# Score order at the start and a moved normalization at the end of a sandwich transformer block

## The chip, the cores and the metric

One core of a Trainium2 chip runs the kernel; the metric is the device time of one execution in microseconds, and the median over runs is compared. A profile is one further execution, recorded by the hardware profiler. Engines are called PE (TensorE), DVE (VectorE), ACT (ScalarE), POOL (GpSimd) and SP (SyncE, which here only issues DMAs).

## The reference

x has 16 batches of 512 tokens with 128 channels. Two sublayers, each with a LayerNorm before and after it:

```python
x = x + layernorm(attention(layernorm(x)))   # 16 heads of 8, fenwick mask, softmax, W_proj
x = x + layernorm(ffn(layernorm(x)))
# ffn(z): z_prev is z moved by one token
r   = sigmoid((mu_r * z + (1 - mu_r) * z_prev) @ W_r.T)
k   = (mu_k * z + (1 - mu_k) * z_prev) @ W_k.T
out = r * (square(relu(k)) @ W_v.T)
```

The mask leaves each token at most 10 source tokens, itself and those 1, 2, 4, ..., 256 back, so attention is done offset by offset, without a full score matrix.

## The kernel before

Batches are worked in eight pairs; s = 0 and 1 are the two batches of a pair. A token t sits on partition t // 4 with j = t % 4, so a tile of one batch is 128 x 4 x 128. For each pair the stages are: LayerNorm of x, transposes on PE, keys, queries and values on PE; products of q and k for the ten offsets (DVE, at the start also POOL) in three chunks of four, four and two offsets, `QK_CHUNKS`; scores (PE sums the products over each head); softmax; probabilities transposed, times values (DVE and POOL), summed on PE; projection, LayerNorm, x1; then the FFN and the last LayerNorm.

Each engine has its own program, written by hand, and runs it strictly in order; engines meet by semaphores alone. The order is `begin()` (first pair, start of the second), a loop whose `slot` works on three pairs at once at different stages, and `end()` (rest of the seventh and eighth pairs, named `seventh` and `eighth`). The change touches `begin` on PE and `end` on all engines.

What the steps of the prediction name, with lines of before:

- `copy_queries(s)` (L974) computes the first pair's queries a second time, into ff_ps; ACT copies them to SBUF (`keep_queries`, L762, tile attT), where POOL can read them, and POOL forms the products of one chunk of each batch (`first_score_products`, L387: chunk 2 of batch 0, chunk 1 of batch 1). DVE forms the others (`score_products`, L591).
- `transpose_ffn_weights` (L980) also writes ff_ps and so waits for both copies of the queries (`q_kept`); ACT then scales the FFN weights (L752 to L757).
- `scores(pair, s, chunk, rank)` (L1013) waits for DVE's count `qk_ready[s]` to reach rank, or for POOL's `qk_pool` where rank is 0. Scores of both batches are summed into sc_ps; after the last chunk, DVE subtracts the maximum (L599, L602).
- `keep_clock(free, n)` (L968): n matmuls into an unused place, fillers that compute nothing that is used.
- `residual1` (DVE, L642): x1 = x + LayerNorm. `variance2` (ACT, L854): variance of x1 by Square with an accumulator; its mean is that of x, as the LayerNorm added has mean zero. `coef2` (POOL, L393, L396): reciprocal root and shift. `normalize_x1` (ACT, L767, tile xn2) and its transpose (PE, L1060), copied to xe (ACT, L816).
- `ffn_keys` (L1073 to L1078): for batch 0 of a pair, the mix with the previous token is done by two weight matrices, wk_cur and wk_prev, that hold mu_k and 1 - mu_k. For batch 1, ACT makes a scaled copy of the transposed x1 (`scaled_x1`, L822, xm1), DVE mixes (`mix`, L631, xk1), and PE needs one matmul with wk_t. `ffn_gate` (L1066, L1067) uses weight matrices for both batches.
- `relu_squared` (ACT, L831, L833), `ffn_values` (PE, L1085, into ff_ps), `gate_tanh` (ACT, L827), `gate` (DVE, L668: u from th and ff_ps), `statistics_u` (DVE, L561, L564), and for the last pair `last_subtract_mean` (L651), POOL's `last_scale4`, and `last_residual2` (L660, tile o_sb), behind which SP stores the batch. `residual2` (POOL, L434) is the same for other pairs.
- `variance3` (ACT, L845): variance of the projection, behind PE's L1054.

Of the kernel before, what the change touches and what calls it, by code (L numbers as in the profile page):

```python
# [10 lines left out]
NJ = T // P  # L11
# [47 lines left out]
def attention_ffn_block(nc, x, W_qkv, b_qkv, W_proj, b_proj, W_r, W_k, W_v, mu_r, mu_k, out):  # L59
# [7 lines left out]
    with ctx:  # L67
# [82 lines left out]
        pool_const, wT_ps = sem("pool_const"), sem("wT_ps")  # L150
        bp_step, mu_ready = sem("bp_step"), sem("mu_ready")
        ident_step = sem("ident_step")
        un_last, out_last = sem("un_last"), sem("out_last")
        q_copied, q_kept, qk_pool = sem("q_copied"), sem("q_kept"), sem("qk_pool")
        veps_ready = {n: sem(f"{n}_veps_ready") for n in LN}
# [16 lines left out]
        x1_ready = sem("x1_ready")  # L172
# [120 lines left out]
        def _(pool):  # L293
# [96 lines left out]
            def coef2(pair, s):  # L390
# [5 lines left out]
                nc.gpsimd.tensor_tensor(shift["ln2"][:, s, :], negm1[par][:, s, :], rstd["ln2"][:, s, :], ALU.mult)\  # L396
                  .then_inc(coef_ready["ln2"], 1)

            def coef3(pair, s):
                pool.wait_ge(var_ready["ln3"], nth(pair, s))  # L400
                nc.gpsimd.tensor_tensor(rstd["ln3"][:, s, :], var["ln3"][:, s, :], minus_half[:, s, :], ALU.pow)\  # L401
                  .then_inc(coef_ready["ln3"], 1)
# [59 lines left out]
            def end():  # L462
                coef3(seventh, 1)
                coef2(seventh, 1)
                normalize_probabilities(eighth, 0)
                normalize_probabilities(eighth, 1)
                value_products(eighth, 0, 2)
                value_products(eighth, 0, 0)
                value_products(eighth, 0, 1)
                value_products(eighth, 1, 0)  # L470
                value_products(eighth, 1, 1)
                value_products(eighth, 1, 2)
                coef4(seventh, 0)
                coef3(eighth, 0)
                coef2(eighth, 0)
                coef3(eighth, 1)
                residual2(seventh, 0)
                coef2(eighth, 1)
                coef4(seventh, 1)
                last_scale4(0)  # L480
                residual2(seventh, 1)
                last_scale4(1)
# [4 lines left out]
        def _(dve):  # L487
# [148 lines left out]
            def residual1(pair, s):  # L636
# [6 lines left out]
                                                          x_res[par][:, s, j, :], ALU.mult, ALU.add)  # L643
                last.then_inc(x1_ready, 1)

            def last_subtract_mean(s):

                dve.wait_ge(mv_ready["ln4"], nth(eighth, s))
                dve.wait_ge(out_ready, nth(seventh, s))
                for j in range(NJ):  # L650
                    last = nc.vector.tensor_scalar(un[s][:, j, :], u[s][:, j, :], mv["ln4"][:, s, j, 0:1], None, ALU.subtract)  # L651
                last.then_inc(un_last, 1)
# [47 lines left out]
            def end():  # L700
# [22 lines left out]
                value_products_moved(1, 3)  # L723
                value_products(eighth, 1, 1)
                residual1(eighth, 0)
                gate(seventh, 1)
                statistics_u(seventh, 1)
                residual1(eighth, 1)
                gate(eighth, 0)
                mix(eighth)  # L730
                statistics_u(eighth, 0)
                last_subtract_mean(0)
                last_residual2(0)
# [8 lines left out]
        def _(act):  # L742
# [192 lines left out]
            def end():  # L935
# [7 lines left out]
                relu_squared(seventh, 1)  # L943
                normalize_ffn(seventh, 0)
                attention_out(eighth, 1)
                variance2(eighth, 0)
                variance3(eighth, 1)
                normalize_x1(eighth, 0)
                transposed_x1(eighth, 0)
                variance2(eighth, 1)  # L950
                relu_squared(eighth, 0)
                normalize_x1(eighth, 1)
                gate_tanh(eighth, 0)
                transposed_x1(eighth, 1)
                scaled_x1(eighth)
                normalize_ffn(seventh, 1)
                gate_tanh(eighth, 1)
                relu_squared(eighth, 1)

            schedule(act, begin, slot, end)  # L960

# [1 line left out]
        def _(pe):  # L963
# [91 lines left out]
                last.then_inc(y_ps, 1)  # L1055

            def transpose_x1(pair, s):
                pe.wait_ge(xn2_ready, nth(pair, s))
                for j in range(NJ):
                    last = nc.tensor.transpose(at_ps[s][:, pos(j), :], xn2[s][:, j, :], ident)  # L1060
                last.then_inc(xn2T_ps, 1)
# [6 lines left out]
                last.then_inc(r_ps, 1)  # L1068

            def ffn_keys(pair, s):  # L1070
                if s:
                    pe.wait_ge(xk_ready, pairs(pair))
                    nc.tensor.matmul(ff_ps[:, :, :], wk_t[:, :], xk1[:, :], start=True, stop=True).then_inc(kk_ps, 1)  # L1073
                    return
# [13 lines left out]
            def begin():  # L1088
# [10 lines left out]
                copy_queries(0)  # L1099
                keep_clock(free, 2)  # L1100
                keys(first, 1)
                queries(first, 1)
                copy_queries(1)
                transpose_ffn_weights()
                keep_clock(free, 3)
                pe.wait_ge(k_ready, nth(first, 1))
                values(first, 0)
                keep_clock(free, 5)
                pe.wait_ge(pool_const, 7)
                scores(first, 0, 2, 0)  # L1110
                scores(first, 0, 0, 3)
                scores(first, 0, 1, 1)
                pe.wait_ge(v_ready, nth(first, 0))
                values(first, 1)
                scores(first, 1, 0, 1)
# [94 lines left out]
            def end():  # L1210
# [41 lines left out]
                ffn_values(eighth, 0)  # L1252
                transpose_x1(eighth, 1)
                keep_clock(free, 2)
                pe.wait_ge(th_ready, nth(eighth, 0))
                ffn_gate(eighth, 1)
                pe.wait_ge(u_ready, nth(eighth, 0))
                ffn_keys(eighth, 1)
                keep_clock(free, 5)
                ffn_values(eighth, 1)  # L1260

            schedule(pe, begin, slot, end)
# [22 lines left out]
```

## Time and profile before

| | us |
|---|---|
| runs, median of 3 | 313.38 |
| lowest, highest | 313.33, 313.40 |
| profiled execution | 313.47 |
| its span | 311.7 |
| PE busy | 289.0 (93%) |
| DVE busy | 272.1 (87%) |
| POOL busy | 224.2 (72%) |
| ACT busy | 218.8 (70%) |

The span reaches from the first to the last instruction or transfer of the profile. A row of the timeline is start, duration, engine, line and operation, `out<-in`, the shapes and how many instructions it merges; in brackets is the idle time before them with the releaser. A row of the chain of waits is start, duration and what the chain ran through: the chain is followed back from the last instruction, at each step to what released it or to the instruction before it on its engine. Matmul instructions in 32-bit floats appear twice in the profile.

### The profile page before, as it was taken

Reading aid. Unit: us, or ns where it says so; the run is one execution under the profiler, and the core shown is the slowest. Engines: PE = TensorE matmul, PEld = TensorE weight load, DVE = VectorE, ACT = ScalarE, POOL = GpSimd, SP = SyncE. Lnnn points to the kernel's source line nnn. Section 1 sums busy time; section 2 is a strip of 40 time slices with the busy share of each in tenths; the row PEclk is TensorE's granted clock in tenths of the full one; section 3 lists DMA queues with packets and bytes.
Section 4 is the critical chain, followed back from the end, with each engine's and each line's share of the span. In section 5 each row is a group of like instructions: output and inputs, shape, how many; then the busy total and the mean of one; then the engine's idle time right before and its main releaser. Section 6 shows DMA issues by size and latency. Waiting matters only on the chain.

```text
span 311.7 us, 6646 instructions
## 1 busy us (share of the span) xinstructions
PE 289.0 (93%) x2213; PEld 225.5 (72%) x2213; DVE 272.1 (87%) x743; ACT 218.8 (70%) x610; POOL 224.2 (72%) x330
## 2 busy tenths in 40 slices
PE   7789999899998999899989999899989999999980
PEld 7456796488857795688749785789658884898770
DVE  5895999989998999989998999899998989697165
ACT  1341725986889679985898678966998578829870
POOL 5363595489966998499857997599839995484631
PEclk9999999999999999999999999999999999999996
DMA  6120030000130003100310013000110011000003
GB/s 168 72 99 1 2 135 3 0 1 2 74 130 0 4 7 130 67 0 0 135 67 0 0 67 124 11 0 0 67 67 0 0 67 67 2 0 2 2 1 135
DMA packets 7218, 13.33 MB, mean 43 GB/s; under 512 B 1312, under 2 KB 2080, under 8 KB 7200
## 3 DMA queue, kind: packets, MB, share of 16 engines
q1 hardware_dynamic: 5216, 8.85, 8.1%
q10 hardware_dynamic: 1984, 4.26, 3.7%
q8 instruction: 9, 0.15, 0.2%
q14 instruction: 9, 0.07, 0.1%
HBM read 4.72 MB, written 4.19 MB: 29 GB/s over the span
## 4 chain that ended last, share of the span: by engine, by line
PE 57%; ACT 29%; DVE 5%; POOL 4%; issue 2%; DMA 1%; DVEq 0%; POOLq 0%; ACTq 0%
PE at_ps L1029 21%; ACT yn L845 5%; ACT xn L854 5%; PE xk_ps L991 5%; ACT xn L767 4%; PE ff_ps L1085 4%; PE q_ps L997 4%; PE sc_ps L1022 4%; ACT un L767 3%; ACT prob L801 3%; PE at_ps L968 3%; PE xk_ps L1002 3%; POOL ln_rstd L401 3%; PE xk_ps L986 2%; PE at_ps L1054 2%; DVE x L642 2%
## 5 line engine op out<-in xcount | busy, mean ns | idle before, releaser
L241 POOL TENSOR_TENSOR pv<-probT,v_sb 128x512 f32<-128x512 f32 (+3 forms) x118 | 98.1, 873 | 6.0 <-ACT probT L805 5.8
L591 DVE SCALAR_TENSOR_TENSOR qk<-q_ps,b_col,k_sb 128x256 f32<-128x256 f32 (+6 forms) x178 | 95.0, 609 | 2.3 <-PE q_ps L997 0.8
L1029 PEld LDWEIGHTS at_ps<-ident,pv 128*128 128x128 f32 x640 | 72.5, 141 | 18.2 <-issue 14.2
L1029 PE MATMUL at_ps<-ident,pv 128*128 128x128 f32 x640 | 79.3, 273 | 0.1
L231 DVE TENSOR_TENSOR pv<-sc_ps,v_sb 128x512 f32<-128x512 f32 (+3 forms) x74 | 43.2, 647 | 0.0
L393 POOL TENSOR_TENSOR ln_rstd<-ln_var,minus_half 128x4 f32<-128x4 f32 x16 | 16.1, 1009 | 33.2 <-ACT xn L854 33.2
L1013 PE MATMUL sc_ps<-qk,head_sum 128*32 128x512 f32 (+1 forms) x384 | 37.8, 526 | 0.0
L420 POOL TENSOR_TENSOR prob<-prob,inv 128x640 f32<-128x640 f32 x16 | 20.5, 1291 | 16.1 <-DVE inv L611 16.1
L854 ACT ACTIVATE xn<-x,negm_c 128x128 f32<-128x128 f32 x64 | 24.9, 391 | 6.9 <-DVE x L642 6.9
L330 POOL TENSOR_TENSOR ln_rstd<-ln_veps,minus_half 128x4 f32<-128x4 f32 (+1 forms) x23 | 27.7, 1204 | 1.8
L845 ACT ACTIVATE yn<-at_ps,eps_share 128x128 f32<-128x128 f32 x64 | 22.6, 364 | 8.8 <-PE at_ps L1054 8.8
L767 ACT ACTIVATE xn<-x,ln_shift,ln_rstd 128x128 f32<-128x128 f32 x64 | 26.2, 485 | 0.0
L1066 PE MATMUL xk_ps<-wr_cur,xe 128*128 128x128 f32 x128 | 24.8, 275 | 0.3 <-ACT xe L816 0.3
L1067 PE MATMUL xk_ps<-wr_prev,xe 128*128 128x128 f32 x128 | 24.7, 275 | 0.0
L790 ACT ACTIVATE k_sb<-xk_ps,b_col 128x512 f32<-128x512 f32 x16 | 11.0, 688 | 18.2 <-PE xk_ps L991 18.2
L767 ACT ACTIVATE xn<-x_sb,ln_shift,ln_rstd 128x128 f32<-128x128 f32 x56 | 23.0, 482 | 0.3 <-POOL ln_shift L341 0.2
L767 ACT ACTIVATE un<-u,ln_shift,ln_rstd 128x128 f32<-128x128 f32 x56 | 23.0, 490 | 0.0
L668 DVE SCALAR_TENSOR_TENSOR u<-th,ff_ps 128x512 f32<-128x512 f32 x16 | 10.9, 682 | 12.9 <-PE ff_ps L1085 6.6
L642 DVE SCALAR_TENSOR_TENSOR x<-at_ps,ln_rstd,x_res 128x128 f32<-128x128 f32 x64 | 17.9, 342 | 4.8 <-POOL ln_rstd L401 4.8
L1013 PEld LDWEIGHTS sc_ps<-qk,head_sum 128*32 128x32 f32 x384 | 10.2, 109 | 15.4 <-issue 10.8
L838 ACT ACTIVATE attT<-at_ps,b_col 128x512 f32<-128x512 f32 x16 | 11.0, 688 | 14.4 <-PE at_ps L1029 14.4
L1066 PEld LDWEIGHTS xk_ps<-wr_cur,xe 128*128 128x128 f32 x128 | 20.1, 192 | 0.9 <-issue 0.5
(116 smaller groups left out, 605.2 us busy)
## 6 DMA issues: line engine op xcount, KB each, us to landing
x_sb<-in_L_attn_x SPq DMA_DIRECT2D x16, 256.0 KB, 3.0
x_res<-x_sb ACTq DMA_DIRECT2D x8, 512.0 KB, 2.9
out<-o_sb SPq DMA_DIRECT2D x7, 512.0 KB, 2.8
out<-o_sb SPq DMA_DIRECT2D x2, 256.0 KB, 2.3
w_qkv<-in_L_attn_W_qkv SPq DMA_DIRECT2D x1, 192.0 KB, 4.5
w_proj<-in_L_attn_W_proj SPq DMA_DIRECT2D x1, 64.0 KB, 4.8
bp_all<-in_L_attn_b_proj ACTq DMA_DIRECT2D x1, 64.0 KB, 5.6
w_ffn<-in_L_ffn_W_r SPq DMA_DIRECT2D x1, 64.0 KB, 4.5
```

Of the source, the lines that this page charges most:

```text
L231: done = nc.vector.tensor_tensor(pv[s][:, n, js:js + blocks, :].rearrange("p j (h d) -> p j h d", d=DH), sc_ps[:, w, :].rearrange("p (j s ...
L241: last = nc.gpsimd.tensor_tensor(pv[s][:, n, js:js + blocks, :].rearrange("p j (h d) -> p (j h) d", d=DH), probT[s][:, w, jt * H:(jt + blo ...
L330: return nc.gpsimd.tensor_tensor(rstd[n][:, at, :], veps[n][:, at, :], minus_half[:, at, :], ALU.pow)
L591: last = nc.vector.scalar_tensor_tensor(qk[s][:, n, jt, pt], source[:, jt, pt], b_col[:, 0:1], k_sb[s][:, js, ps], ALU.add, ALU.mult)
L642: last = nc.vector.scalar_tensor_tensor(x1[par][s][:, j, :], at_ps[s][:, j, :], rstd["ln3"][:, s, j:j + 1], x_res[par][:, s, j, :], ALU.mu ...
L767: last = nc.scalar.activation(dst[s][:, j, :], src(j), ACT.Identity, bias=shift[n][:, s, j:j + 1], scale=rstd[n][:, s, j:j + 1])
L845: last = nc.scalar.activation(yn[s][:, j, :], at_ps[s][:, j, :], ACT.Square, scale=C ** -0.5, bias=eps_share[:, :], accum_out=var["ln3"][: ...
L854: last = nc.scalar.activation(xn2[s][:, j, :], x1[par][s][:, j, :], ACT.Square, scale=C ** -0.5, bias=negm1_c[par][:, s, j:j + 1], accum_o ...
L1013: done = nc.tensor.matmul(sc_ps[32 * j:32 * j + 32, offsets, :], head_sum[:, s, :], qk[s][:, offsets, j, :], start=(s == 0), stop=(s == 1) ...
L1029: done = nc.tensor.matmul(at_ps[s][:, jt, :], pv[s][:, m, js, :], ident2[:, P - a:2 * P - a], start=opens and jt == 0, stop=closes and jt ...
L1066: nc.tensor.matmul(xk_ps[:, j, :], cur(s, j), wr_cur[:, :], start=True, stop=False)
L1067: last = nc.tensor.matmul(xk_ps[:, j, :], prev(s, j), wr_prev[:, :], start=False, stop=True)
```

## The change

PE's `begin`: the copy of the second batch's queries goes ahead of the queries themselves, values and scores of batch 0 follow at once, in the order chunk 1, 2, 0, the transposes of the FFN weights come behind them, and eight fillers are gone. For the last pair: the statistics of x1 are taken on DVE by BN instructions (`last_statistics_x1`) instead of on ACT by `variance2`; POOL adds epsilon and forms the coefficients (`last_coef2`); batch 1's normalize is on DVE (`last_normalize_x1`); its keys come from weight matrices, so `scaled_x1` and `mix` are gone there; its keys are ahead of its gate on PE and ACT, and five fillers are gone.

```diff
 POOL
+            def last_coef2(s):
+                at = slice(s, s + 1)
+                pool.wait_ge(mv2_last, s + 1)
+                nc.gpsimd.tensor_tensor(veps["ln2"][:, at, :], mv["ln1"][:, at, :, 1], eps_col[:, at, :], ALU.add).then_inc(veps_ready["ln2"], 1)
+                pool.wait_ge(veps_ready["ln2"], s + 1)
+                nc.gpsimd.tensor_tensor(rstd["ln2"][:, at, :], veps["ln2"][:, at, :], minus_half[:, at, :], ALU.pow)\
+                  .then_inc(rstd_ready["ln2"], 1)
+                pool.wait_ge(rstd_ready["ln2"], nth(eighth, s))
+                nc.gpsimd.tensor_tensor(shift["ln2"][:, at, :], negm1[1][:, at, :], rstd["ln2"][:, at, :], ALU.mult)\
+                  .then_inc(coef_ready["ln2"], 1)
                 coef3(eighth, 0)
-                coef2(eighth, 0)
+                last_coef2(0)
                 coef3(eighth, 1)
                 residual2(seventh, 0)
-                coef2(eighth, 1)
+                last_coef2(1)
                 coef4(seventh, 1)
 DVE
+            def last_statistics_x1(s):
+                dve.wait_ge(x1_ready, nth(eighth, s))
+                for j in range(NJ):
+                    last = nc.vector.bn_stats(stat["ln1"][:, s, j, :], x1[1][s][:, j, :])
+                dve.drain()
+                for j in range(NJ):
+                    last = nc.vector.bn_aggr(mv["ln1"][:, s, j, :], stat["ln1"][:, s, j, :])
+                last.then_inc(mv2_last, 1)
+            def last_normalize_x1():
+                dve.wait_ge(coef_ready["ln2"], nth(eighth, 1))
+                dve.wait_ge(xe_ready, nth(seventh, 1))
+                for j in range(NJ):
+                    last = nc.vector.tensor_scalar(xn2[1][:, j, :], x1[1][1][:, j, :], rstd["ln2"][:, 1, j:j + 1],
+                                                   shift["ln2"][:, 1, j:j + 1], ALU.mult, ALU.add)
+                last.then_inc(xn2_last, 1)
                 residual1(eighth, 0)
+                last_statistics_x1(0)
                 gate(seventh, 1)
                 statistics_u(seventh, 1)
                 residual1(eighth, 1)
+                last_statistics_x1(1)
+                last_normalize_x1()
                 gate(eighth, 0)
-                mix(eighth)
                 statistics_u(eighth, 0)
 ACT
                 attention_out(eighth, 1)
-                variance2(eighth, 0)
                 variance3(eighth, 1)
                 normalize_x1(eighth, 0)
                 transposed_x1(eighth, 0)
-                variance2(eighth, 1)
                 relu_squared(eighth, 0)
-                normalize_x1(eighth, 1)
                 gate_tanh(eighth, 0)
                 transposed_x1(eighth, 1)
-                scaled_x1(eighth)
                 normalize_ffn(seventh, 1)
+                relu_squared(eighth, 1)
                 gate_tanh(eighth, 1)
-                relu_squared(eighth, 1)
 PE
             def transpose_x1(pair, s):
-                pe.wait_ge(xn2_ready, nth(pair, s))
+                if s and pair is eighth:
+                    pe.wait_ge(xn2_last, 1)
+                else:
+                    pe.wait_ge(xn2_ready, nth(pair, s))
             def ffn_keys(pair, s):
-                if s:
+                if s and pair is not eighth:
                 keys(first, 1)
+                copy_queries(1)
                 queries(first, 1)
-                copy_queries(1)
-                transpose_ffn_weights()
-                keep_clock(free, 3)
                 pe.wait_ge(k_ready, nth(first, 1))
                 values(first, 0)
-                keep_clock(free, 5)
                 pe.wait_ge(pool_const, 7)
+                scores(first, 0, 1, 1)
                 scores(first, 0, 2, 0)
                 scores(first, 0, 0, 3)
-                scores(first, 0, 1, 1)
+                transpose_ffn_weights()
                 pe.wait_ge(v_ready, nth(first, 0))
...
                 transpose_x1(eighth, 1)
                 keep_clock(free, 2)
+                pe.wait_ge(u_ready, nth(eighth, 0))
+                ffn_keys(eighth, 1)
                 pe.wait_ge(th_ready, nth(eighth, 0))
                 ffn_gate(eighth, 1)
-                pe.wait_ge(u_ready, nth(eighth, 0))
-                ffn_keys(eighth, 1)
-                keep_clock(free, 5)
                 ffn_values(eighth, 1)
```

PE in `begin`, from the keys of the second batch to its last scores, before (32x256 is a chunk of two offsets, 32x512 one of four; ff_ps from xnT1 is the copy of the queries, at_ps1 from ident2 the fillers):

```order
L991 MATMUL xk_ps<-xnT1,w_qkv 128x512
L997 MATMUL at_ps0<-xnT1,w_qkv 128x512
L974 MATMUL ff_ps<-xnT1,w_qkv 128x512
L980 MATMUL ff_ps<-ident2,w_ffn 128x128 x3
L968 MATMUL at_ps1<-ident2 128x128 x3
L1002 MATMUL xk_ps<-w_qkv,xnT0 128x128 x4
L968 MATMUL at_ps1<-ident2 128x128 x5
L1013 MATMUL sc_ps<-qk0,head_sum 32x256 x4
L1013 MATMUL sc_ps<-qk0,head_sum 32x512 x8
L1002 MATMUL xk_ps<-w_qkv,xnT1 128x128 x4
L1013 MATMUL sc_ps<-qk1,head_sum 32x512 x4
```

And the same stretch now:

```order
L1021 MATMUL xk_ps<-xnT1,w_qkv 128x512
L1004 MATMUL ff_ps<-xnT1,w_qkv 128x512
L1027 MATMUL at_ps0<-xnT1,w_qkv 128x512
L1032 MATMUL xk_ps<-w_qkv,xnT0 128x128 x4
L1043 MATMUL sc_ps<-qk0,head_sum 32x512 x4
L1043 MATMUL sc_ps<-qk0,head_sum 32x256 x4
L1043 MATMUL sc_ps<-qk0,head_sum 32x512 x4
L1010 MATMUL ff_ps<-ident2,w_ffn 128x128 x3
L1032 MATMUL xk_ps<-w_qkv,xnT1 128x128 x4
L1043 MATMUL sc_ps<-qk1,head_sum 32x512 x4
```

The two kinds of queries changed places, the weight transposes moved behind the three chunks of batch 0, and the fillers between are gone.

DVE in `end`, from x1 of the last pair's batch 0 to the statistics of its first u, before (x1_10 and x1_11 are x1 of batches 0 and 1, u1 at first that of the seventh pair):

```order
L642 SCALAR_TENSOR_TENSOR x1_10<-at_ps0,ln3_rstd,x_res1 128x128 x4
L668 SCALAR_TENSOR_TENSOR u1<-th1,ff_ps 128x512
L561 BN_STATS ln4_stat<-u1 128x6 x4
L564 BN_AGGR ln4_mv<-ln4_stat 128x2 x4
L642 SCALAR_TENSOR_TENSOR x1_11<-at_ps1,ln3_rstd,x_res1 128x128 x4
L668 SCALAR_TENSOR_TENSOR u0<-th0,ff_ps 128x512
L631 SCALAR_TENSOR_TENSOR xk1<-xe1,mu_col,xm1 128x128 x2
L631 SCALAR_TENSOR_TENSOR xk1<-xe1,mu_col,xm1 128x256
L561 BN_STATS ln4_stat<-u0 128x6 x4
```

And now:

```order
L655 SCALAR_TENSOR_TENSOR x1_10<-at_ps0,ln3_rstd,x_res1 128x128 x4
L663 BN_STATS ln1_stat<-x1_10 128x6 x4
L666 BN_AGGR ln1_mv<-ln1_stat 128x2 x4
L700 SCALAR_TENSOR_TENSOR u1<-th1,ff_ps 128x512
L574 BN_STATS ln4_stat<-u1 128x6 x4
L577 BN_AGGR ln4_mv<-ln4_stat 128x2 x4
L655 SCALAR_TENSOR_TENSOR x1_11<-at_ps1,ln3_rstd,x_res1 128x128 x4
L663 BN_STATS ln1_stat<-x1_11 128x6 x4
L666 BN_AGGR ln1_mv<-ln1_stat 128x2 x4
L674 TENSOR_SCALAR xn2_1<-x1_11,ln2_rstd,ln2_shift 128x128 x4
L700 SCALAR_TENSOR_TENSOR u0<-th0,ff_ps 128x512
L574 BN_STATS ln4_stat<-u0 128x6 x4
```

Two groups of statistics and one normalize came into DVE's queue ahead of the gate of batch 0 (u0), and the mix behind that gate is gone.

## Rows read from the trace of the kernel before

**Rows 1.** Chain of waits at the start: start, duration, what it ran through.

```profile
16.92 0.87 PE ff_ps L974 x2
...
18.64 0.52 PE ff_ps L980 x3
...
19.83 0.89 PE xk_ps L1002 x8
...
21.84 2.29 PE sc_ps L1013 x24
24.13 1.09 PE xk_ps L1002 x8
25.22 2.29 PE sc_ps L1013 x24
```

**Rows 2.** Timeline at the start, ACT, POOL and DVE.

```profile
17.81 0.69 ACT L762 ACTIVATE attT<-ff_ps,b_col 128x512 f32<-128x512 f32 x1 [1.03 <-PE ff_ps L974]
18.58 4.56 POOL L387 TENSOR_TENSOR qk<-attT,k_sb 128x504 f32<-128x504 f32 x4 [2.42 <-ACT attT L762]
...
18.88 3.88 DVE L591 SCALAR_TENSOR_TENSOR qk<-at_ps,b_col,k_sb 128x512 f32<-128x512 f32 x8
...
27.57 0.82 DVE L599 TENSOR_REDUCE mx<-sc_ps 128x64 f32<-128x640 f32 x1 [3.58 <-PE sc_ps L1013]
```

**Rows 3.** Timeline at the end, closing residual, last values and last gate.

```profile
302.52 2.08 DVE L660 SCALAR_TENSOR_TENSOR o_sb<-un,ln_rstd,x 128x128 f32<-128x128 f32 x4 [0.56 <-DVE un L651]
...
302.53 1.16 PE L1085 MATMUL ff_ps<-wv_t,kact 128*128 128x128 f32 x8 [0.23 <-ACT kact L833]
...
304.53 0.67 DVE L668 SCALAR_TENSOR_TENSOR u<-th,ff_ps 128x512 f32<-128x512 f32 x1
```

**Rows 4.** Timeline at the end, around x1 of the last pair.

```profile
286.04 0.69 DVE L668 SCALAR_TENSOR_TENSOR u<-th,ff_ps 128x512 f32<-128x512 f32 x1 [1.13 <-PE ff_ps L1085]
...
286.20 1.05 PE L1054 MATMUL at_ps<-wp_c,attT 128*128 128x128 f32 x8
...
287.37 0.35 ACT L845 ACTIVATE yn<-at_ps,eps_share 128x128 f32<-128x128 f32 x1
...
287.70 0.38 DVE L564 BATCH_NORM_AGGREGATE ln_mv<-ln_stat 128x2 f32<-128x6 f32 x4
...
289.97 1.12 DVE L642 SCALAR_TENSOR_TENSOR x<-at_ps,ln_rstd,x_res 128x128 f32<-128x128 f32 x4 [1.89 <-POOL ln_rstd L401]
...
293.46 1.02 POOL L393 TENSOR_TENSOR ln_rstd<-ln_var,minus_half 128x4 f32<-128x4 f32 x1 [2.29 <-ACT xn L854]
```

**Rows 5.** Timeline at the start, DVE's normalize of x.

```profile
9.26 1.11 DVE L530 TENSOR_SCALAR xn<-x_sb,ln_rstd,ln_shift 128x128 f32<-128x128 f32 x4 [0.54 <-POOL ln_shift L353]
```

**Rows 6.** Timeline at the end, the FFN of the last pair.

```profile
292.00 1.10 PE L1076 MATMUL ff_ps<-xe,wk_cur 128*128 128x512 f32 x2 [0.33 <-ACT xe L816]
...
295.60 1.06 PE L1085 MATMUL ff_ps<-wv_t,kact 128*128 128x128 f32 x8
...
296.86 0.66 PE L1060 MATMUL at_ps<-ident,xn 128*128 128x128 f32 x4 [0.21 <-ACT xn L767]
...
297.56 0.60 ACT L816 ACTIVATE xe<-at_ps 128x512 f32<-128x512 f32 x1 [0.27 <-PE at_ps L1060]
...
298.62 1.64 ACT L767 ACTIVATE un<-u,ln_shift,ln_rstd 128x128 f32<-128x128 f32 x4
...
299.70 0.86 DVE L561 BATCH_NORM_STATS2 ln_stat<-u 128x6 f32<-128x128 f32 x4
...
300.16 1.02 PE L1073 MATMUL ff_ps<-xk,wk_t 128*128 128x512 f32 x2
```

**Rows 7.** Busy by stretch (PE, PEld, DVE, ACT, POOL, clock, DMA); fillers' durations, ns.

```profile
18.00:20.00 2.00, 1.36 (x12) 1.39 (x13) 2.00 (x4) 0.50 (x1) 1.42 (x2) 1.00 0.66 254
...
L968 PE MATMUL at_ps<-ident x5: 421/422/579, 1.8 to 2.8; 128*128 128x128 f32 x5
...
L968 PE MATMUL at_ps<-ident x21: 275/275/275, 27.8 to 30.0; 128*128 128x128 f32 x21
```

More of the change, by code:

```diff
@@ L152, in attention_ffn_block @@
         ident_step = sem("ident_step")
+        mv2_last, xn2_last = sem("mv2_last"), sem("xn2_last")
         un_last, out_last = sem("un_last"), sem("out_last")
```

## The prediction

> **What bounds the kernel now.** I read the chain of waits first. It is followed back from the last store without a break to the first load of x: the loop between start and end is one chain of handshakes among the engines, so a microsecond taken out of the start shifts all that follows, unless something tied to absolute time takes its place. Then I read the two places that the diff touches, at the start and at the end. All times below are microseconds of the profiled execution of before.
>
> At the start, TensorE (PE) is the chain from 16.92 to 27.51. Its queries of the second batch and their copy end at 17.79; the copy goes through ScalarE (ACT, 17.81 to 18.50) before PE may transpose the FFN weights at 18.64, three fillers and the values of batch 0 follow, five more fillers, and only then the six score chunks [rows 1, 2]. VectorE (DVE) waits 3.58 for the last of them and starts its maximum at 27.57; so it is free at 23.99 [rows 2]. PE is late, and part of what it does meanwhile is filler.
>
> At the end, the last pair passes once through normalize, transpose, two FFN matmuls, and the closing LayerNorm. What decides there is DVE's last gate (u of batch 1), at 304.53. Its matmuls begin at 302.53 and take 1.16, so they are done at 303.69, but DVE is inside the closing residual of batch 0 (302.52, four instructions in 2.08) [rows 3]. From the gate on, nothing in the diff differs.
>
> **The start, part by part.** Copy and queries of the second batch change places; each is the same two passes (0.87 for the one in the chain), so both still end at 17.79, and the copy now ends at 16.92. The weight transposes move behind the scores of batch 0, so PE no longer waits for ACT between 17.79 and 18.64: 0.85 gone. Three and five fillers go: 0.67 and 1.12. The rest is the same work in another order: 17.79 + 0.89 (values 0) + 2.29 (three chunks) + 0.52 (transposes) + 1.09 (values 1) + 2.29 = 24.87, against 21.84 to 27.51 for the same scores before [rows 1]. **Gain 2.64.** Joins between groups could cost some tenths more than these rows show; I take 2.3 to 2.65 as its bounds.
>
> That holds if every chunk's products are there when PE reaches it. Batch 0: chunk 1 is first in DVE's queue and chunk 2 first in POOL's, which has it done before batch 1's products; chunk 0 is done when DVE goes on to batch 1 at 18.88, and PE, at 18.68 with the first, reaches it at about 20.1. Batch 1: DVE's eight products run from 18.88 to 22.76 [rows 2] and do not move, since they wait for DVE itself and the swapped queries are there at 17.79. PE reaches the first chunk at 22.58 and the second at about 23.5, after DVE's 22.76. POOL's four products took 4.56 from 18.58, behind ACT's copy [rows 2]. ACT sat idle 1.03 before that copy, so it follows the earlier matmul by 0.87: POOL runs 17.71 to 22.27, and PE wants them at about 24.1. ACT's six weight copies now follow the transposes at 21.5; they used idle time before and do so now. DVE is free at 23.99, 0.9 ahead of the new 24.87, so the maximum starts at 24.9 and everything behind it moves by 2.6. The x loads and DVE's statistics of the second pair do not move and are ahead of their users.
>
> **The end, part by part.** The changed pieces are placed on the clock of before, without the shift.
> - ACT loses variance2 of batch 0, 1.5 of work ahead of variance3 of batch 1. That is worth far less, because variance3 waits for PE's projection, 286.20 to 287.25, and began at 287.37 [rows 4]: I take 0.06, bounds 0 and 0.1. On DVE the statistics of batch 0 go into the 1.13 that DVE idled ahead of the seventh pair's gate at 286.04, from 284.91 on. The same instructions on u, four BN statistics and four aggregates, ran from the end of that gate, 286.73, to 288.08: 1.35 [rows 4]. So they end at 286.26 and push the seventh pair's gate and statistics back by 0.2 to 0.3, which POOL uses only after 294. POOL's coefficients are one power of 1.02 [rows 4] and two small instructions, with their handshakes some 0.3 each: 1.65, an estimate; ready at 287.95, ahead of ACT, which is free at 288.8. So normalize, transpose and keys of batch 0 go as before.
> - Batch 1's x1 began at 289.97 and took 1.12 [rows 4]; now 289.91 to 291.03. Statistics on DVE: 292.38. POOL: 294.05 (its queue holds one seventh residual ahead, that of batch 0, whose inputs are long there). Normalize on DVE is not in this trace at that place; the same operation and shape took 1.11 at the start [rows 5], and two-input work of that shape 2.08 with POOL beside it [rows 3]. I take 1.1, as the form is the same, to 295.2, with 296.2 as the late bound. Before, ACT had it ready when PE began at 296.86 [rows 6].
> - PE is in order and reaches the transposes behind the values of batch 0, which took 1.06 from 295.60 [rows 6], less 0.06. So they start at 296.5, even at the late bound: only 0.36 of the earlier normalize counts. Transposes 0.66, ACT's copy 0.60 with 0.03 ahead [rows 6]: xe is ready at 297.8.
> - Scaled copy on ACT and mix on DVE fall away; the keys are formed by weight matrices as batch 0's are. For batch 0, keys and gate together run from 292.00 to the values at 295.60: 3.60 [rows 6]. With some 0.1 from copy to matmul, 297.9 + 3.60 = 301.5. ACT squares the keys meanwhile: before, from their matmul's end at 301.18 to the values at 302.53, 1.35 [rows 3, 6]; now from about 299.9, halfway, to 301.25. The normalize of the seventh pair, 1.64 [rows 6], stands ahead of it on ACT, to 299.4. The five fillers ahead of the last values go; PE has its gate matmuls there now.
> - Values of batch 1: 301.5 plus 1.06 to 1.16: 302.6; DVE's gate at 302.7. DVE must be free by then. Gate 0 follows values 0 (296.7, taking 0.67), with no mix behind it. Before, statistics 0 began at 299.70 and the closing residual, behind subtraction and POOL's scale, at 302.52, 2.82 later [rows 3, 6]; now 297.4 + 2.82 = 300.2, plus 2.08 (I keep the slow value, as POOL's last seventh residual comes beside it again) = 302.3. Free, by 0.4.
>
> **Gain 304.53 - 302.7 = 1.83**, bounds 1.2 and 2.1. Sum: 2.64 + 1.83 = 4.47. The profiled execution took 313.47 in all; 313.47 - 4.47 = **309.0**. The median of the runs is 0.09 lower than that execution, which I leave inside the range.
>
> **The fillers and the clock.** The granted clock of PE is 1.00 (2.4 GHz) from 18 to 20, where PE idled up to 18.64 [rows 7]. The change has one idle stretch fewer there than before. The Trainium skill ("TensorE: Matmul & The Clock Gate", Part 1) says that "the default state is throttled, and activity releases the throttle", which speaks against taking fillers out; by that rule, were it to bite here, the time is that of the third rival, and by the row it is 309.0. The trace agrees with the row's side as far as it goes.
>
> **Rivals.**
> 1. The end's gain is lost on DVE: with x1's statistics and a normalize added, DVE's closing residual of batch 0 ends after 302.7, or the transposes wait for the new normalize beyond 296.5. Slack is 0.4 and 1.3; 1.83 or more of lateness beyond it leaves the start alone: 313.47 - 2.64 = 310.8. For it: the residual's 2.08 [rows 3] shows how DVE can lose time beside POOL. Against: the mix leaves the same queue.
> 2. The start's gain is lost: POOL's products for batch 1, now earlier beside DVE, stretch as DVE's residual did (2.08 against the 1.11 of the nearest form, 1.87 times): 17.71 + 8.5 = 26.2, where PE wants them at 24.1; 2.1 of 2.64 goes, 311.1. If nothing of it passes through the loop, 311.6. Against: these products already ran beside DVE's from 18.88 on [rows 2].
> 3. Slower: PE's clock falls to 1.2 GHz where eight fillers went. The first fillers of the program took 421 ns, like ones later 275, 1.53 times [rows 7]. From 16.92 to 24.87, and then 7.3 of fillers and transposes that decide together with DVE, ACT and POOL, 15.3 of work would grow by 8.1: 313.47 - 4.47 + 8.1 = 317.1. It decides from about 8.4 of PE work at that level. Against: the clock's row.
>
> **How the numbers follow.** Forecast 0.84, rival 1 0.06, rival 2 0.05 (both still faster), the change doing nothing that shows 0.02, rival 3 0.03. About 0.2% (0.6) is what a measurement of this kernel can tell from no change: faster 0.95, same 0.02, slower 0.03. Range: the bounds of the gains, 2.65 + 2.1 and 2.3 + 1.2, give 308.7 to 310.0; 0.2 below for the median and small joins, and up to rival 1: 308.5 to 310.8.
>
> **What would show it.** The maximum starts at about 24.9 with DVE's idle before it near 0.9; PE has no idle between 16.1 and 24.9, clock 1.00. The loop is as long as before. In the end, counted from the end of the loop, DVE's new normalize ends over 1 ahead of PE's transposes, the last values follow the gate matmuls with no filler, and DVE waits some 0.4 for them before the last gate; from there to the end as before. Wrong if the scores of batch 1 wait for POOL or DVE, if variance3 starts much before 287.25, or if the last gate starts when a DVE instruction ends.

## The result, and the profile after

The changed kernel took **308.35 us** (median of 4 runs, 308.29 to 308.42), the kernel before 313.37 beside it (4 runs, 313.33 to 313.40): ratio 0.9841, 95% interval 0.9828 to 0.9853, 5.02 us less. The forecast was 309.0 with a range of 308.5 to 310.8: the direction and both places are right, and the gain is larger than forecast, by more than the range allows (by 0.15). The profiled execution took 308.42, against the profiled 313.47 of before.

The head of the page after; PE and ACT are busy for less time, DVE for 2.8 us more, and PE's granted clock is at its upper level (2.4 GHz) up to the last slice:

```profile
span 306.7 us, 6591 instructions
...
PE 284.1 (93%) x2178; PEld 222.8 (73%) x2193; DVE 274.9 (90%) x760; ACT 213.8 (70%) x589; POOL 224.3 (73%) x332
...
PEclk9999999999999999999999999999999999999997
```

The chain of waits at the start of the kernel after (start, duration, what it ran through), to be read against [rows 1]:

```profile
16.86 0.86 PE at_ps L1027 x2
17.72 0.89 PE xk_ps L1032 x8
18.61 2.29 PE sc_ps L1043 x24
20.90 0.48 PE ff_ps L1010 x3
21.38 0.89 PE xk_ps L1032 x8
22.27 2.29 PE sc_ps L1043 x24
24.56 5.78 PE at_ps L998 x50
```

It is PE without a gap. Queries and copy of the second batch end at 17.72, the last score at 24.56: 6.84, where before it was 17.79 to 27.51, 9.72. **The start gave 2.88**; the forecast was 2.64. Row by row, the second values (21.38) took 0.89, where I had put 1.09, and the transposes (20.90) 0.48 for 0.52. The other engines there, from the timeline:

```profile
16.90 0.69 ACT L796 ACTIVATE attT<-ff_ps,b_col 128x512 f32<-128x512 f32 x1 [0.17 <-PE ff_ps L1004]
17.67 4.56 POOL L388 TENSOR_TENSOR qk<-attT,k_sb 128x504 f32<-128x504 f32 x4 [1.57 <-ACT attT L796]
...
18.83 3.87 DVE L604 SCALAR_TENSOR_TENSOR qk<-at_ps,b_col,k_sb 128x512 f32<-128x512 f32 x8
...
24.62 0.82 DVE L612 TENSOR_REDUCE mx<-sc_ps 128x64 f32<-128x640 f32 x1 [0.69 <-PE sc_ps L1043]
```

POOL's products run 0.91 earlier and are as long as before (4.56), DVE's stay in place [rows 2], and DVE's idle before the maximum fell from 3.58 to 0.69. DVE's products, which end at 22.70, were nearly too late: PE's weight load (PEld) for the second chunk of batch 1 waited for them, 0.40 where such loads otherwise wait 0.30, though the scores took 2.29 as before:

```profile
22.75 0.13 PEld L1043 LDWEIGHTS sc_ps<-qk,head_sum 128*32 128x32 f32 x4 [0.40 <-DVE qk L604]
```

The maximum moved by 2.95, and the shift passed through the loop whole: batch 0's residual, which before came from 283.78 on, starts at 280.76, 3.02 earlier.

The end, from the timeline of the kernel after, against [rows 3, 4, 6]:

```profile
280.76 1.13 DVE L655 SCALAR_TENSOR_TENSOR x<-at_ps,ln_rstd,x_res 128x128 f32<-128x128 f32 x4 [0.56 <-POOL ln_rstd L414]
...
284.29 0.37 ACT L879 ACTIVATE yn<-at_ps,eps_share 128x128 f32<-128x128 f32 x1 [1.37 <-PE at_ps L1084]
...
284.70 0.20 POOL L409 TENSOR_TENSOR ln_shift<-negm,ln_rstd 128x4 f32<-128x4 f32 x1
...
285.67 1.65 ACT L801 ACTIVATE xn<-x,ln_shift,ln_rstd 128x128 f32<-128x128 f32 x4
...
291.08 1.13 DVE L674 TENSOR_SCALAR xn<-x,ln_rstd,ln_shift 128x128 f32<-128x128 f32 x4 [1.69 <-POOL ln_shift L409]
...
292.41 1.06 PE L1118 MATMUL ff_ps<-wv_t,kact 128*128 128x128 f32 x8
293.30 0.60 PE L1093 MATMUL at_ps<-ident,xn 128*128 128x128 f32 x4
...
294.68 1.10 PE L1109 MATMUL ff_ps<-xe,wk_cur 128*128 128x512 f32 x2 [0.33 <-ACT xe L850]
...
297.13 2.09 DVE L692 SCALAR_TENSOR_TENSOR o_sb<-un,ln_rstd,x 128x128 f32<-128x128 f32 x4 [0.56 <-DVE un L683]
298.27 1.06 PE L1118 MATMUL ff_ps<-wv_t,kact 128*128 128x128 f32 x8
...
299.45 0.69 DVE L700 SCALAR_TENSOR_TENSOR u<-th,ff_ps 128x512 f32<-128x512 f32 x1 [0.23 <-PE ff_ps L1118]
```

The new normalize on DVE ends at 292.21, and PE comes to its transposes at 293.30, behind the values of batch 0. Keys and gate take 294.68 to 298.27, 3.59. The closing residual ends at 299.22, so DVE waits 0.23 for PE before the last gate. From batch 0's residual to that gate it is 18.69 (280.76 to 299.45), before 20.75 (283.78 to 304.53): **the end gave 2.06**; the forecast was 1.83. I call this the distance below.

One pair of rows of before bears on the difference; it did not stand ahead of the prediction. The timeline of the kernel before, batch 0's normalize of x1 on ACT and the coefficient that it needs:

```profile
288.63 0.20 POOL L396 TENSOR_TENSOR ln_shift<-negm,ln_rstd 128x4 f32<-128x4 f32 x1
...
288.87 1.65 ACT L767 ACTIVATE xn<-x,ln_shift,ln_rstd 128x128 f32<-128x128 f32 x4
```

ACT's own work ahead of that normalize, variance3 of batch 1, ended at about 288.8, and I took ACT for what the normalize waited for. But POOL's shift ended there too, at 288.83. After the change the shift is ready at 284.90, 0.77 ahead of the normalize.

### The profile page after: what moved, and what is told of

Its sections match the earlier page's. It is cut to its first block, busy times and chain, and to the rows that moved or that the text cites. A ratio compares the mean times of both kernels' runs of the same rounds, so it can differ in the third digit from the quotient of the medians.

```text
span 306.7 us, 6591 instructions
## 1 busy us (share of the span) xinstructions
PE 284.1 (93%) x2178; PEld 222.8 (73%) x2193; DVE 274.9 (90%) x760; ACT 213.8 (70%) x589; POOL 224.3 (73%) x332
## 4 chain that ended last, share of the span: by engine, by line
PE 60%; ACT 28%; POOL 4%; DVE 4%; issue 2%; DMA 1%; DVEq 0%; POOLq 0%; ACTq 0%
PE at_ps L1059 21%; PE ff_ps L1118 5%; ACT yn L879 5%; PE xk_ps L1021 5%; ACT xn L888 4%; PE q_ps L1027 4%; ACT xn L801 4%; PE sc_ps L1052 4%; ACT un L801 4%; PE at_ps L1084 3%; ACT prob L835 3%; PE xk_ps L1032 3%; POOL ln_rstd L414 3%; PE xk_ps L1100 3%; PE xk_ps L1099 3%; PE xk_ps L1016 2%
## 5 line engine op out<-in xcount | busy, mean ns | idle before, releaser
L394 POOL TENSOR_TENSOR ln_rstd<-ln_var,minus_half 128x4 f32<-128x4 f32 x14 | 14.1, 1006 | 27.3 <-ACT xn L888 27.3
L888 ACT ACTIVATE xn<-x,negm_c 128x128 f32<-128x128 f32 x56 | 21.8, 392 | 6.9 <-DVE x L655 6.9
L801 ACT ACTIVATE xn<-x,ln_shift,ln_rstd 128x128 f32<-128x128 f32 x60 | 24.6, 486 | 0.0
L1032 PEld LDWEIGHTS xk_ps<-w_qkv,xnT 128*128 128x128 f32 x128 | 15.6, 191 | 6.3 <-issue 5.5
```

The lines of the kernel that those rows point to most:

```text
L801: last = nc.scalar.activation(dst[s][:, j, :], src(j), ACT.Identity, bias=shift[n][:, s, j:j + 1], scale=rstd[n][:, s, j:j + 1])
L888: last = nc.scalar.activation(xn2[s][:, j, :], x1[par][s][:, j, :], ACT.Square, scale=C ** -0.5, bias=negm1_c[par][:, s, j:j + 1], accum_o ...
L1032: last = nc.tensor.matmul(xk_ps[:, j, :], xnT[s][:, j, :], w_qkv[:, 2 * C:3 * C], start=True, stop=True)
```

## Experiments

Each was timed against the kernel before on the same chip, where the kernel before took 313.29 to 313.34. Times are medians. Differences from the change are differences from 308.35, its median both in the first runs and in e9. None leaves out any of the reference's computation; fillers compute nothing that is used.

**The two halves apart.** e1_start_only is the kernel before with the new start, e2_end_only the kernel after with the old one. The edit of e1 (e2 makes the same in reverse, on the kernel after):

```diff
-                queries(first, 1)
                 copy_queries(1)
-                transpose_ffn_weights()
-                keep_clock(free, 3)
+                queries(first, 1)
...
-                keep_clock(free, 5)
...
+                scores(first, 0, 1, 1)
                 scores(first, 0, 2, 0)
                 scores(first, 0, 0, 3)
-                scores(first, 0, 1, 1)
+                transpose_ffn_weights()
```

> The kernel before with the new start alone. Theory (two gains that add up, the start worth what the maximum moved in the trace of the change): the maximum of the first pair starts near 24.6 instead of 27.6 and the time falls by 2.9 to 3.0, to about 310.4. By the prediction's term, 2.64, it would be 310.7. Rival (the start's gain is partly given back in the loop, and the end is worth more than it seems): a fall of 2 or less, 311.4 or more.

> The kernel before with the new end alone. Theory: the last gate moves by 2.0 to 2.1 against the first residual of the last pair, so 311.3; by the prediction's term, 1.83, 311.5. With the start alone the two falls add up to that of the whole change, 5.0. Rival (the parts help each other): the sum misses 5.0 by over 0.3.

e1: 310.42 (310.34 to 310.52), ratio 0.9908 [0.9893, 0.9923], 2.92 less than before; its distance is 280.64 to 301.39, 20.75, that of before to the digit. e2: 311.27 (311.23 to 311.49), 0.9935 [0.9922, 0.9949], 2.07 less. Together 4.99 of the 5.02: the halves are independent, and each is larger than its term in my sum, by 0.28 and 0.24.

**The change again**, beside the later experiments, as their control.

> The changed kernel as it is, beside the three that follow on one chip, since differences of 0.1 to 0.4 are at stake. Theory and rival alike: 308.3 to 308.5, last gate about 18.7 behind the first residual of the last pair.

308.35 (308.29 to 308.44), 0.9842 [0.9828, 0.9856], distance 18.67.

**The eight fillers of the start back**, in the new order (e3_fillers_back).

```diff
                 queries(first, 1)
+                keep_clock(free, 3)
                 pe.wait_ge(k_ready, nth(first, 1))
                 values(first, 0)
+                keep_clock(free, 5)
```

> The changed kernel with the three and the five fillers back at their places ahead of and behind the values of batch 0. Theory (on the path fillers cost what they take): 0.67 + 1.12 = 1.79 more than the change, 310.1. Rival (the gain is the wait for ACT and the order, the fillers fell into time in which PE waits for products anyway): no more than 0.5 slower than the change, 308.9 or less.

310.17 (310.11 to 310.35), 0.9899 [0.9883, 0.9914]: 1.82 more than the change. Two rows of its chain, and DVE's maximum:

```profile
17.77 0.67 PE at_ps L998 x6
...
19.33 1.12 PE at_ps L998 x10
```

```profile
26.45 0.82 DVE L612 TENSOR_REDUCE mx<-sc_ps 128x64 f32<-128x640 f32 x1 [2.48 <-PE sc_ps L1043]
```

0.67 + 1.12 = 1.79, and the maximum is late by 1.83 (26.45 against 24.62). Fillers on a chain that is PE alone cost their whole time, and give nothing back there: the clock is 1.00 with and without them. Of the start's 2.88 this leaves 1.09, which no run takes apart; by the rows it is the 0.85 of the wait for ACT's copy, and 0.24 by which groups in the new order took less than I had put.

**The transposes out of the chain** (e7_transposes_later, and again as e12_transposes_again). They go behind all the scores, where PE fills its time anyway, and ACT's weight copies move behind them.

```diff
                 scores(first, 0, 0, 3)
-                transpose_ffn_weights()
...
                 scores(first, 1, 1, 0, final=True)
-                keep_clock(free, 25)
+                transpose_ffn_weights()
+                keep_clock(free, 23)
...
                 values(first, 0)
-                prepare_ffn_weights()
...
+                prepare_ffn_weights()
                 attention_out(first, 0)
```

> The changed kernel, but the transposes of the FFN weights stand behind the last scores of the first pair in place of two of the 25 fillers, and ACT scales these weights only ahead of the first projection, where it waits for PE. Theory: the 0.48 of transposes leaves the path; if values behind scores take 0.2 more than behind transposes, as the two traces suggest (1.09 against 0.89), 0.28 is left of it: 308.0 to 308.1. Without such a cost of joining 307.9. Rival (DVE's second statistics, or ACT, take their place): 308.3 or more.

> Once more the kernel with the weight transposes behind the last scores, beside the change on one chip. Theory: 0.24 to 0.3 less than the change. Rival (the difference seen was between chips): within 0.1 of the change.

308.09 (308.06 to 308.29), 0.9836 [0.9823, 0.985], and 308.12 (308.0 to 308.15), 0.9833 [0.9819, 0.9847], against 308.35: 0.23 to 0.26 less, the fastest kernel of this study, by little. The chain of e7:

```profile
18.58 2.29 PE sc_ps L1043 x24
20.86 1.09 PE xk_ps L1032 x8
21.95 2.33 PE sc_ps L1043 x24
```

The 0.48 of the transposes left the chain, but the same four value matmuls (eight records) take 1.09 again, now that they follow scores. In e2 and before they follow scores and take 1.09; in the kernel after they follow transposes, and batch 0's follow fillers or queries everywhere: 0.89. **The 0.20 belongs to the order, not to the matmuls**, and that is the larger part of what my start term missed.

The last scores took 2.33 here, in place of 2.29. The timeline shows what they met: the weight load of their second chunk waits for DVE's products, which end at 22.67.

```profile
22.71 0.61 PEld L1043 LDWEIGHTS sc_ps<-qk,head_sum 128*32 128x32 f32 x16 [0.68 <-DVE qk L604]
```

So PE is no longer alone on the chain here: by this row, less work on PE ahead of these scores would next meet DVE's products.

**The other fillers of that place away** (e8_no_fillers), those behind the last scores.

```diff
                 scores(first, 1, 1, 0, final=True)
-                keep_clock(free, 25)
```

> The changed kernel without the 25 fillers between the last scores and the transposes of the second pair; PE idles there for some 5.8. Theory (fillers beside softmax cost nothing, and serve the clock alone): if the granted clock stays at 2.4 GHz, the same time as the change, 308.35 within 0.2; if it falls to 1.2 GHz, the matmuls behind take up to twice as long for a while and the time rises by 1 or more. Rival (these fillers are on the path): faster than the change by over 0.3.

310.27 (310.14 to 310.39), 0.9903 [0.9888, 0.9918]: 1.92 more. The first row is from its timeline, the others are its stretches (stretch, length, busy time of PE, PEld, DVE, ACT and POOL, granted clock, DMA share and GB/s):

```profile
30.37 1.09 PE L1016 MATMUL xk_ps<-ident,xn 128*128 128x128 f32 x4 [5.79 <-ACT xn L801]
```

```profile
26.00:28.00 2.00, 0.00 (x0) 0.00 (x0) 1.97 (x4) 1.27 (x3) 0.69 (x2) 1.00 0.00 0
28.00:30.00 2.00, 0.00 (x0) 0.00 (x0) 1.93 (x4) 2.00 (x5) 0.69 (x1) 0.62 0.00 0
30.00:32.00 2.00, 1.63 (x8) 1.66 (x9) 1.97 (x3) 0.73 (x3) 1.87 (x2) 0.50 0.00 0
...
34.00:36.00 2.00, 2.00 (x11) 1.76 (x10) 0.38 (x1) 0.38 (x1) 0.00 (x0) 0.68 0.00 0
36.00:38.00 2.00, 2.00 (x11) 1.01 (x10) 2.00 (x4) 1.39 (x3) 1.71 (x3) 1.00 0.00 0
```

PE starts again when it did before (30.37 against 30.35), but at a clock of 0.50, that is 1.2 GHz, and the next multiply on DVE is at 35.62 instead of 33.77. So here the fillers hold the clock through a wait of 5.8; the eight that the change removed were not needed for it, as the clock stays at 1.00 without them. The rule that I cited ("the default state is throttled, and activity releases the throttle", the Trainium skill, "TensorE: Matmul & The Clock Gate", Part 1) shows in this run, and not in the change, where the clock stays at 1.00.

**The new normalize back on ACT** (e4_normalize_on_act): in turn DVE's queue, ACT's, and the wait of PE's transposes.

```diff
                 last_statistics_x1(1)
-                last_normalize_x1()
...
                 relu_squared(eighth, 0)
+                normalize_x1(eighth, 1)
...
-                if s and pair is eighth:
-                    pe.wait_ge(xn2_last, 1)
-                else:
-                    pe.wait_ge(xn2_ready, nth(pair, s))
+                pe.wait_ge(xn2_ready, nth(pair, s))
```

> The changed kernel, but the last batch's normalize of x1 is on ACT again, behind the squared keys of batch 0 as before. Theory (PE takes the transposes behind the values of batch 0, so only some 0.35 of the earlier normalize counts): 0.3 to 0.4 more than the change, 308.7. Rival (the normalize is on the path with its whole lead of about 1.5): 309.8.

308.95 (308.94 to 308.98), 0.9861 [0.9846, 0.9876]: 0.60 more; the distance is 19.11, 0.42 more. From its timeline, where batch 0's residual starts at 280.72:

```profile
293.63 0.66 PE L1090 MATMUL at_ps<-ident,xn 128*128 128x128 f32 x4 [0.22 <-ACT xn L800]
...
294.08 0.69 DVE L700 SCALAR_TENSOR_TENSOR u<-th,ff_ps 128x512 f32<-128x512 f32 x1 [4.73 <-ACT th L860]
...
297.64 2.09 DVE L692 SCALAR_TENSOR_TENSOR o_sb<-un,ln_rstd,x 128x128 f32<-128x128 f32 x4 [0.56 <-DVE un L683]
...
298.66 1.06 PE L1115 MATMUL ff_ps<-wv_t,kact 128*128 128x128 f32 x8
...
299.83 0.69 DVE L700 SCALAR_TENSOR_TENSOR u<-th,ff_ps 128x512 f32<-128x512 f32 x1
```

Counted from batch 0's residual, PE's transposes are 0.37 later than in the change (12.91 behind it, for 12.54) and its last values 0.43 (17.94 for 17.51). That is the whole 0.42: only what PE loses counts, near what I had expected. There is a second effect, which costs nothing that this run shows. The tanh of batch 0 is queued behind the normalize on ACT, so gate 0 comes 0.54 later, and the closing residual ends at 299.73, level with PE's values (299.72); in the change DVE was 0.11 ahead of them. The rest of the 0.60 lies outside the span (see "Still open").

**The mix kept** (e5_mix_kept), with the statistics and the normalize on DVE as in the change: in turn DVE's queue, ACT's, and PE's keys, which are one matmul on the mix again and stand behind the gate matmuls.

```diff
                 gate(eighth, 0)
+                mix(eighth)
...
                 transposed_x1(eighth, 1)
+                scaled_x1(eighth)
                 normalize_ffn(seventh, 1)
-                relu_squared(eighth, 1)
                 gate_tanh(eighth, 1)
+                relu_squared(eighth, 1)
...
-                if s and pair is not eighth:
+                if s:
```

> The changed kernel, but the last batch's keys by a scaled copy on ACT and the mix on DVE as before, behind its gate on PE; without the five fillers. Theory (the mix sits in DVE's queue between gate and statistics of batch 0 and delays its closing residual, behind which the last gate waits): the statistics begin 1.8 later, the last gate at the residual's end, 1.6 more than the change, 309.9. Rival (PE's longer keys by weight matrices eat what the mix costs): within 0.3 of the change.

309.76 (309.75 to 310.11), 0.9888 [0.9873, 0.9903]: 1.41 more; distance 20.15. From its timeline:

```profile
294.66 0.68 ACT L857 ACTIVATE xm<-at_ps,one_minus_mu 128x512 f32<-128x512 f32 x1
295.38 1.01 DVE L644 SCALAR_TENSOR_TENSOR xk<-xe,mu_col,xm 128x128 f32<-128x128 f32 x3 [0.88 <-ACT xm L857]
...
299.13 2.08 DVE L692 SCALAR_TENSOR_TENSOR o_sb<-un,ln_rstd,x 128x128 f32<-128x128 f32 x4 [0.56 <-DVE un L683]
299.14 1.16 PE L1120 MATMUL ff_ps<-wv_t,kact 128*128 128x128 f32 x8 [1.35 <-ACT kact L868]
301.13 0.68 DVE L700 SCALAR_TENSOR_TENSOR u<-th,ff_ps 128x512 f32<-128x512 f32 x1
```

The values are done at 300.30, but DVE waits for ACT's scaled copy, mixes, and only then takes the statistics of batch 0; its closing residual ends at 301.21 and the last gate stands directly behind. This is the bound of the old end, and my rival 1 as a kernel: with the mix, over two thirds of the end's gain (1.41 of 2.06) is gone. The mix, off PE's path, sat on DVE's.

**Batch 0's variance back on ACT** (e6_variance_on_act, and again as e11_variance_again). In the edit stand, in turn, POOL's queue, DVE's and ACT's; the two waits in last_coef2 then count to 1 instead of 2.

```diff
-                last_coef2(0)
+                coef2(eighth, 0)
...
-                last_statistics_x1(0)
...
+                variance2(eighth, 0)
                 variance3(eighth, 1)
```

> The changed kernel, but the variance of x1 of the last pair's batch 0 is on ACT again, with its coefficients from the accumulated squares; batch 1's statistics stay on DVE. Theory (variance of the projection waits for PE anyway, and what counts is 0.06 of it and some 0.12 by which the normalize of batch 0 waited for POOL's coefficients): 0.1 to 0.2 more than the change, 308.5. Rival (ACT is the path there and its 1.5 of squares counts): 309.8.

> Once more the kernel whose batch 0 variance is on ACT, beside the change on one chip: its trace shows a last gate 0.17 later against the first residual, its runs 0.4. Theory (the trace is right, what is over lies outside the span): 0.1 to 0.25 more than the change here. Rival (something in the span that the profiled run did not have): 0.35 or more.

308.78 (308.65 to 308.85), 0.9857 [0.9842, 0.9873], and 308.72 (308.51 to 308.9), 0.985 [0.9836, 0.9864]: 0.37 to 0.43 more. Its timeline:

```profile
285.55 0.20 POOL L397 TENSOR_TENSOR ln_shift<-negm,ln_rstd 128x4 f32<-128x4 f32 x1
...
285.79 1.65 ACT L800 ACTIVATE xn<-x,ln_shift,ln_rstd 128x128 f32<-128x128 f32 x4
```

The shift ends at 285.75 and the normalize follows, as in the kernel before, though variance3 began at 284.29 as in the change (where the normalize came at 285.67). So the normalize was held by POOL's coefficient, by 0.12. Another 0.06 is variance3 itself: batch 0's residual starts at 280.70 here, so variance3 comes 3.59 behind it, in the change 3.53. The distances are 18.86 and 18.87, 0.17 to 0.20 more than with the change, as expected. The runs say twice that, more than I had expected both times (see "Still open").

**Fillers ahead of the last values** (e10_end_fillers): five of them back.

```diff
                 ffn_gate(eighth, 1)
+                keep_clock(free, 5)
                 ffn_values(eighth, 1)
```

> The changed kernel with the five fillers back ahead of the last values. Theory (in the change PE is what the last gate waits for, by 0.23, and nothing else is behind it): 5 matmuls, 0.55 more than the change, 308.9; DVE's idle ahead of the last gate grows from 0.23 to 0.8. Rival (squared keys or DVE hold the gate as before, where these fillers cost nothing): the time of the change.

309.49 (309.41 to 309.64), 0.9877 [0.9861, 0.9893]: 1.14 more, twice what I had expected. From its timeline:

```profile
298.36 1.28 PE L998 MATMUL sc_ps<-ident 128*128 128x128 f32 x10
299.48 1.06 PE L1118 MATMUL ff_ps<-wv_t,kact 128*128 128x128 f32 x8
...
300.65 0.69 DVE L700 SCALAR_TENSOR_TENSOR u<-th,ff_ps 128x512 f32<-128x512 f32 x1 [1.34 <-PE ff_ps L1118]
```

Each of the five fillers is two records, which I had counted as one: 1.12 from 298.36 to the values, 0.224 for a filler. DVE's idle before the last gate rose by as much, from 0.23 to 1.34. So PE decides the last gate, in the change too.

## Why the prediction was right, and where it was wrong

- **The start, mechanism: right.** PE alone is the chain, its wait for ACT is gone, the fillers cost exactly 0.67 and 1.12 (e3), POOL and DVE have their products in time (DVE with less to spare than I had, 22.76 against 23.5: a weight load waited for it), the maximum moved and the loop carried it on. DVE's idle before the maximum is 0.69, where I wrote near 0.9.
- **The start, size: the failed step.** In the sum that ends at 24.87 I took 1.09 for the values of batch 1 from a row where they stand behind scores [rows 1]; in the new order they stand behind the transposes and took 0.89, as in the other row, where they stand behind fillers. With 0.04 on the transposes this makes 0.24: 2.88 for 2.64. I did write that joins between groups are uncertain, but only that they "could cost some tenths more". So 2.65 stood as the upper bound of the gain, 0.01 above the value, and a join that became cheaper had no room. e7 shows it in the other direction.
- **The end, mechanism: right but for one wait.** DVE's normalize is ready 1.09 ahead of PE, keys and gate take 3.59 (3.60 was taken), the closing residual took 2.09 beside POOL's add at 297.01, and DVE is free before PE's values, by 0.23 instead of 0.4. The pieces don't add up: with the mix kept 1.41 is lost (e5), with the fillers 1.14 (e10), with the normalize on ACT 0.42 of the distance (e4), more than the 2.06 together, since each of them left in place becomes the bound.
- **The end, size: 2.06 for 1.83, that wait and a join.** I let batch 0's normalize "go as before", on ACT. It waited for POOL's coefficient, a wait that I had put at nothing, and 0.12 more came free (e6). The transposes began 0.89 after the values of batch 0, which are counted with 1.06 in their row but overlap their successor; I had taken 0.96: another 0.07. These two make 0.19 of 0.23. The bound of 2.1 held it.
- **The rest.** Against the profiled execution I was 0.58 too high: 0.24 and 0.23 as above, 0.07 that the queries of the second batch ended earlier (17.72), 0.07 that the loop came out shorter, less 0.03 behind the last gate. The runs show no cause in the change for either 0.07. On the chain the first load of x took 3.47 in this profile and 3.52 in that of before (3.51 in e3, where those queries end at 17.77, and 3.37 in e1, where they end at 17.62): the queries follow it, and 0.05 of the first is luck. From the maximum to batch 0's residual it is 256.21 before and 256.14 after; e9 and e10, alike up to there, have 256.11 and 256.22.
- **Rivals.** Rival 1 needed the last gate to follow a DVE instruction; it waits 0.23 for PE. Rival 2 needed POOL's products to stretch; they took 4.56. Rival 3 needed the clock to fall; it is 1.00 from 16 to 32.
- **The range.** 308.5 was built from the upper bounds of both gains, 2.65 and 2.1, less 0.2. With 2.9 in place of 2.65 it would have begun near 308.25 and held the 308.35.

**Still open.** e6 and e11 are slower than the change by 0.37 to 0.43 in the runs and by 0.17 to 0.20 in the distance; e4 by 0.60 and 0.42. The spans of the runs side with the distance: in e6 and e11 they are 306.7 to 307.0, in e4 307.0 to 307.1, with the change 306.6 to 306.7. So e11's 0.37 is the number of its rival without its reason. The rest lies outside the span: time less span is 1.69 to 1.75 with the change, and 1.84 to 2.05 in e4, e6 and e11 in all runs but two (1.71 and 1.82 in e11). What makes this up was not found.

Two orders were not tried alone: that of the three chunks at the start, and keys ahead of gate at the end. For the chunks the rows speak against a large share: values of batch 0 end at 18.61, the chunk of two offsets takes some 0.46 (a fifth of 2.29, an estimate), to 19.07, and DVE has all its products of batch 0 at about 18.9, so the order of before would have found them ready too.

## What to carry to other kernels

Price a group of matmuls by the row with the same kind of neighbour ahead of it, not by any row of the same shape, and let the bound of a join reach both ways. Where two releasers end within a few hundredths, look at both before calling a step unchanged: removing the visible one shows nothing of the other. A filler on a chain that is TensorE alone cost its whole time (1.82 for eight), and 25 of them beside a wait of 5.8 were worth 1.92; the row to ask is the idle time that would stand there without them.

## What the runs showed of the hardware

- Four 128x128 value matmuls (eight records) took 1.09 behind score matmuls on 128x32 tiles (before, e2, e7) and 0.89 behind transposes, queries or fillers. What makes the 0.20 was not tried.
- After PE had idled from 24.6 to 30.4, its granted clock fell to 0.62 and 0.50 in the rows (e8), and was at 1.00 again from 36 on; the twelve transposes of the probabilities took 2.62 there for 1.70.
- DVE's closing residual took 2.08 to 2.09 in every kernel, with POOL's add of 1.27 (297.01 in the kernel after) beside it, and 1.14 for batch 1, alone. DVE's new normalize, with POOL's small 128x4 instructions and their power of 1.01 beside it (291.00 to 292.44), took 1.13, for 1.11 at the start [rows 5].
